# Attention with a top-two expert layer: 28 instead of 32 groups of row maxima ahead of the first window, and their transposes two steps later

## The chip, the cores and the metric

The kernel runs on one core of one Trainium2 chip (trn2). The metric is the device time of one execution in microseconds; the median of three runs stands for a kernel.

## The reference, cut to what matters

```python
xn = layernorm(x)                                   # x: 4 x 1024 x 128, float32
xp = xn + positions
Q, K, V = proj(Wq, bq), proj(Wk, bk), proj(Wv, bv)  # 16 heads of 8
logits = einsum('bhqd,bhkd->bhqk', Q, K) / scale * scale_matrix
out = einsum('bhqk,bhkd->bhqd', softmax(logits), V) @ Wo.T + bo
attn = layernorm_with_gamma_beta(xp + out)
mask = one_hot(top_k(softmax(xn @ gate_w + gate_b), 2)).sum(1)   # 8 experts, 2 per token
ffn = sum over experts e of mask[:, e] * (relu(xn @ w1[e] + b1[e]) @ w2[e] + b2[e])
return x + attn + ffn
```

The softmax is exact: each row of logits has its own maximum subtracted before the exponential.

## The kernel before, in words

Queries and keys are split into three bfloat16 parts each, so that six products of parts stand in 48 rows of a matmul and give float32 precision. The negated maximum of a query row, in three more parts, stands in three further rows of the same operand (QS), so the second product comes out with the maximum already subtracted and ACT only takes the exponential.

The work is cut into 16 units of four heads, and each unit into two halves of the queries: 32 **windows** (NW). A window w has eight steps (STEPS). In each step PE makes four tiles of logits (128 keys by 512 queries, `logits`), ACT takes their exponentials into `probs` (`exponentials`), and PE multiplies the previous step's with the values (`product`).

Ahead of that come the maxima. A **group** of 16 maxima (ITEMS) belongs to each window; one maximum is a product of 128 queries with 1024 keys (`max_half`, two matmuls into two PSUM banks, even ones into banks 0 and 1, odd ones into 2 and 3) and a reduction over it on DVE (`reduce_item`). When a group is read, DVE negates it (`negate`), PE turns it by a transpose into bank 2 (`turn_max`), ACT copies it to SBUF (`take_turned`), POOL splits it into three parts (`split_max`), and SP loads the parts into QS by six small transfers (`load_max`). The first product of window w waits for the six of its group. In the kernel before, window w makes the sixteen maxima of group w + 2, two in each step, so two whole groups (32 maxima) are made before window 0. The turn of group w + 1 stands in step 2 (`t == 1`) of window w. The next odd maximum needs bank 2, so it waits until ACT has copied the turned group.

Windows 6 to 29 also carry the expert layer (`FFN_FIRST`, `FFN_LAST`): in steps 1, 2, 3, 5, 6 and 7 (`FFN_STEPS`, counted there from 0) PE runs hidden or result matmuls of one block of 128 tokens. Steps 4 and 8 have none.

The order on each engine is written out by hand and every engine takes its instructions in that order. SP's queue has, per window, the stores of the last window's sums (`store_sums`), the tokens of a coming block (`load_blocks`), the six small loads (`load_max(w + 1)`), in even windows the 18 loads of a coming unit (`load_unit`), and in windows 8 and 17 the stores of a batch's parts (`store_parts`). `load_blocks(0)`, in window 4, waits until all 64 scatters of tokens to their experts' slots have landed. Before its loop over windows SP has `load_max(0)`, `store_parts(1)`, `load_max(1)`, `load_unit(2)` and four loads of rows of wo. POOL's queue has `split_max`, the copies of values (`stage_v`), the scatters (`rows_of`, in windows 0 to 4), split pieces of later batches (`split`), the placing of expert results and the gathering of weights (`place_results`, `load_weights`, together `ffn`), and adds for the rest of the layer.

Of the kernel before, what the change touches and what calls it, by code (L numbers as in the profile page):

```python
# [21 lines left out]
B, S, D = 4, 1024, 128  # L22
# [9 lines left out]
NW = NU * NC  # L32
# [6 lines left out]
RING = 4  # L39
HALF = UH * CH  # L40
ITEMS = U * NT // NC
LEAD = 2
# [45 lines left out]
def build(nc, x, rby, wqT, bq, wkT, bk, wvT, bv, woT, bo, gamma, beta, gate_w, gate_b, w1, b1T, w2, b2T,  # L88
          ident_in, freq, pos, rank_in, out):
    with ExitStack() as whole:  # L90
# [164 lines left out]
        PROJECT_STEP = 7  # L255
        CREDIT_RESULT = 1
# [105 lines left out]
        with ExitStack() as two:  # L362
# [128 lines left out]
            with nc.Block() as block:  # L491
                @block.sync
                def _(sp):
# [118 lines left out]
                    for w in range(1, NW - 1):  # L612
# [21 lines left out]
                        if w in SPLIT_IN:  # L634
                            store_parts(SPLIT_IN[w])

# [10 lines left out]
                def _(pe):  # L647
# [58 lines left out]
                    def max_wait(i, v, turned=None):  # L706

                        if i == 0:
                            pe.wait_ge(unit_in, (v >> 1) * (LOADS * 16) + (LOADS * 16 + CREDIT_UNIT))
                        if i == turned:  # L710

                            pe.wait_ge(maxT_ready, v + CREDIT_TURNED)

                        pe.wait_ge(item_read, v * ITEMS + (i - 1 + CREDIT_ITEM))

                    def max_half(i, at, c):

                        n = item_at(i)
# [8 lines left out]
                    def max_item(i, v, at, turned=None):  # L727

                        max_wait(i, v, turned)
                        for c in range(NC):  # L730
                            max_half(i, at, c)

                    def turn_max(v, items):


                        pe.wait_ge(max_ready, v + 1)
                        if items:
                            pe.wait_ge(item_read, (v + 1) * ITEMS + (items + CREDIT_ITEM))
                        nc.tensor.transpose(bank[0:ITEMS, TURNED, 0:P], neg_max[:], ident[:]).then_inc(max_turned, 1)
# [83 lines left out]
                    def pair(w, at, steps=(), after=(), i=None, ahead=True, items=True, turn=True, tail_of=None, behind=None):  # L823


                        ahead_at = (at + LEAD) % (2 * RING)
                        form = dict(steps=steps, after=after, wide=not items, after_narrow=turn)
                        if not items and turn:

                            pe.wait_ge(item_read, NW * ITEMS + CREDIT_ITEM)  # L830
# [6 lines left out]
                        for t in range(STEPS):  # L837
                            if items:
                                max_wait(2 * t, w + LEAD)
                            for c in range(NC):  # L840
                                if items:
                                    max_half(2 * t, ahead_at, c)
                                logits(w, at, t, c, **form)
                            if turn and t == 1:
                                turn_max(w + (LEAD - 1), 2 if items else 0)
                            if tail_of is not None and t == PROJECT_STEP:
                                pe.wait_ge(item_read, (w + LEAD) * ITEMS + (2 * t + CREDIT_ITEM))
# [10 lines left out]
                            if items:  # L858
                                max_wait(2 * t + 1, w + LEAD, turned=3)
                            for c in range(NC):  # L860
                                if items:
                                    max_half(2 * t + 1, ahead_at, c)
# [29 lines left out]
                    for i in range(ITEMS):  # L892
                        if i == 1:
                            pe.wait_ge(v_read, 1)
                        max_item(i, 0, 0)
# [18 lines left out]
                    assert LEAD == 2  # L914
                    pe.wait_ge(k_read, B + 1)
                    for i in range(ITEMS):
                        if i == 1:
                            pe.wait_ge(v_read, B)
                        max_item(i, 1, 1, turned=5)
                        if i == 3:  # L920
                            turn_max(0, 4)
# [959 lines left out]
```

## Time and profile before

| | us |
|---|---|
| median of three runs | 916.47 (916.23 to 918.14) |
| the profiled execution | 916.5 |
| its span, first to last instruction | 914.7 |
| PE busy | 833.5 |
| DVE busy | 732.7 |
| ACT busy | 688.7 |
| POOL busy | 443.7 |

The busy times are unions over the span, and matmul ends are modelled, so a busy PE isn't a PE at its peak. The span leaves out some 1.8 us that the device time has around it. Engines work side by side: a busy share alone tells no bound, a window's own timeline does.

### The profile page before, as it was taken

To read this page: it belongs to the slowest core of one execution; us is meant where nothing else is said; L and a number is where in the kernel's file an instruction comes from. 1 tells how busy PE (TensorE), PEld (TensorE's weight loads), DVE (VectorE), ACT (ScalarE), POOL (GpSimd) and SP (SyncE) were. 2 spreads that over 40 slices of the span, in tenths; PEclk is the share of its full clock that TensorE was granted. 3 is DMA by queue.
4 is the path that set the end of the run, shared out by engine and by line. 5 is a ranking of instruction groups with operands and counts; after the bars stand their busy time and mean duration, and the time that the engine had idled before them with its cause. 6 is when DMAs were issued, how large, how long until landed. Compare 5 with 4: busy or idle time off the path is not lost.

```text
span 914.7 us, 16360 instructions
## 1 busy us (share of the span) xinstructions
PE 833.5 (91%) x5643; PEld 318.1 (35%) x5643; DVE 732.7 (80%) x863; ACT 688.7 (75%) x1490; POOL 443.7 (49%) x662
## 2 busy tenths in 40 slices
PE   1789799899899999999999999999999999999974
PEld 1544111111243334343433344343344334434221
DVE  7858989899777798787777898787777897887276
ACT  2313278888788888788888888888888888888862
POOL 1030775765755545445745636365625436365501
PEclk9757679999999999999999999999999999999996
DMA  5358432312242544234342555233342624122263
GB/s 125 92 185 230 91 114 66 94 45 65 86 135 89 176 152 146 70 106 124 91 134 75 178 151 161 74 111 102 103 133 79 193 73 130 49 91 68 62 170 92
DMA packets 67999, 103.18 MB, mean 113 GB/s; under 512 B 12734, under 2 KB 43614, under 8 KB 67918
## 3 DMA queue, kind: packets, MB, share of 16 engines
q0 software_dynamic: 15520, 54.46, 19.4%
q1 hardware_dynamic: 50052, 46.68, 18.0%
q10 hardware_dynamic: 2346, 1.00, 0.5%
q8 instruction: 46, 0.75, 0.3%
q14 instruction: 35, 0.29, 0.1%
HBM read 75.03 MB, written 30.76 MB: 116 GB/s over the span
## 4 chain that ended last, share of the span: by engine, by line
POOL 31%; issue 31%; PE 13%; DMA 10%; ACT 6%; DVE 6%; SPq 2%; POOLq 1%; ACTq 0%; DVEq 0%
POOL slot_rows L1646 7%; POOL shared L1659 5%; DMA shared<-weight_rows,weight_row 4%; DMA y_rows<-shared 3%; POOL y_rows L1671 3%; PE bank L769 3%; ACT shared L1138 3%; PE bank L723 2%; POOL shared L1668 2%; DVE row_max L1317 2%; POOL VS L1629 2%; PE bank L794 2%; ACT shared L1119 2%; PE bank L806 1%; PE bank L669 1%
## 5 line engine op out<-in xcount | busy, mean ns | idle before, releaser
L1317 DVE TENSOR_REDUCE row_max<-bank 128x1 f32<-128x1024 f32 x512 | 615.0, 1220 | 143.2 <-PE bank L723 139.4
L1138 ACT ACTIVATE shared<-bank 128x512 f32<-128x512 f32 x1024 | 541.7, 611 | 104.6 <-PE bank L758 100.1
L723 PE MATMUL bank<-KS,QS 48*128 48x512 bf16 x1024 | 313.9, 397 | 21.9 <-DVE row_max L1317 10.5
L758 PE MATMUL bank<-QS,KS 51*128 51x512 bf16 x1024 | 319.6, 387 | 7.8 <-ACT shared L1138 1.4
L769 PE MATMUL bank<-shared,VS 128*32 128x512 f32 x2048 | 275.0, 609 | 1.2 <-ACT shared L1138 1.1
L723 PEld LDWEIGHTS bank<-KS,QS 48*128 48x128 bf16 x1024 | 60.6, 95 | 295.5 <-issue 139.6
L1629 POOL COPY VS<-V 128x32 f32<-128x32 f32 x128 | 25.2, 211 | 187.5 <-PE bank L769 187.2
L1659 POOL DMA_INDIRECT shared<-weight_rows,weight_row x72 | 69.8, 970 | 62.3 <-DMA shared<-weight_rows,weight_row 48.4
L758 PEld LDWEIGHTS bank<-QS,KS 51*128 51x128 bf16 x1024 | 70.8, 93 | 80.6 <-ACT shared L1138 65.7
L1119 ACT ACTIVATE shared<-bank,shared 128x128 f32<-128x128 f32 x288 | 82.4, 368 | 13.4 <-PE bank L794 13.4
L1671 POOL DMA_INDIRECT y_rows<-shared x72 | 73.4, 1020 | 33.2 <-POOL shared L1668 18.5
L1646 POOL DMA_INDIRECT slot_rows<-XN,slot x64 | 62.7, 980 | 51.6 <-DVE weight_row L1445 33.3
L806 PE MATMUL bank<-shared 128*128 128x128 f32 x576 | 83.2, 287 | 2.4
L794 PE MATMUL bank<-shared 128*128 128x128 f32 x576 | 83.4, 288 | 2.2 <-DMA shared<-weight_rows,weight_row 2.2
L794 PEld LDWEIGHTS bank<-shared 128*128 128x128 f32 x576 | 69.7, 191 | 30.3 <-issue 30.3
L806 PEld LDWEIGHTS bank<-shared 128*128 128x128 f32 x576 | 69.7, 191 | 21.4 <-ACT shared L1138 19.7
L769 PEld LDWEIGHTS bank<-shared,VS 128*32 128x32 f32 x2048 | 40.4, 108 | 92.3 <-issue 90.4
L1668 POOL TENSOR_TENSOR shared<-shared 128x128 f32<-128x128 f32 x72 | 32.6, 453 | 21.1 <-ACT shared L1130 20.3
L1130 ACT COPY shared<-bank 128x256 f32<-128x256 f32 x72 | 26.4, 366 | 15.3 <-PE bank L775 14.8
L1584 POOL TENSOR_TENSOR work<-work 128x1024 f32<-128x1024 f32 x3 | 7.1, 2375 | 50.0 <-PE bank L669 50.0
L661 PE MATMUL bank<-ident,XN 128*128 128x128 f32 x32 | 7.8, 425 | 20.6 <-DVE XN L1233 20.6
L1330 DVE RECIPROCAL work<-work 128x128 f32<-128x128 f32 x24 | 22.6, 943 | 0.0
(233 smaller groups left out, 501.2 us busy)
## 6 DMA issues: line engine op xcount, KB each, us to landing
slot_rows<-shared SPq DMA_DIRECT2D x1, 4644.0 KB, 15.3
shared<-slot_rows SPq DMA_DIRECT2D x24, 193.5 KB
attn_sums<-sums SPq DMA_DIRECT2D x120, 32.0 KB
q_parts_rows<-parts SPq DMA_DIRECT2D x24, 128.0 KB, 2.9
k_parts_rows<-parts SPq DMA_DIRECT2D x12, 256.0 KB, 4.1
KS<-k_parts_rows SPq DMA_DIRECT2D x32, 96.0 KB
QS<-max_parts SPq DMA_DIRECT2D x192, 2.0 KB
work<-attn_sums SPq DMA_DIRECT2D x6, 512.0 KB, 4.8
```

The costliest lines, as they stand in the source:

```text
L723: last = mm(bank[:, 2 * (i % 2) + c, :], QS[rows, q:q + P], KS[rows, k:k + CH], start=True, stop=True)
L758: mm(logits_bank(t, u, wide, steps), KS[rows, k:k + P], QS[rows, q:q + CH], start=True, stop=True).then_inc(tile_ready, 1)
L769: last = mm(bank[32 * u:32 * u + 32, 6, :], VS[:, t, u, :], probs[:, t % 2, turn_of(u), :], start=(t == 0), stop=(t == STEPS - 1))
L794: last = mm(tile_bank(n)[:, m * BLOCK:(m + 1) * BLOCK], WB[:, k, m * P:(m + 1) * P], YX[:, place(i, k, 1), BLOCK:2 * BLOCK], start=True, s ...
L806: last = mm(to[:, 0:D], HID[:, m, :], WB[:, k, F + m * D:F + (m + 1) * D], start=m == 0, stop=m == FT - 1)
L1119: last = nc.scalar.activation(HID[:, m, :], tile_bank(n)[:, m * BLOCK:(m + 1) * BLOCK], ACT.Relu, bias=WB[:, k, B1_AT + m:B1_AT + m + 1])
L1138: nc.scalar.activation(probs[:, t % 2, u, :], logits_bank(t, u, wide, steps), ACT.Exp).then_inc(tile_out, 1)
L1317: v_.tensor_reduce(row_max[:, half, n:n + 1], two_banks(2 * (i % 2)), AX_X, ALU.max).then_inc(item_read, 1)
L1646: pool.indirect_dma_start(out=slot_rows, out_offset=bass.IndirectOffsetOnAxis(ap=slot[:, s, t:t + 1], axis=0), in_=XN[:, t, :], in_offset= ...
L1659: pool.indirect_dma_start(out=WB[:, j % IN_WINDOW, :], out_offset=None, in_=weight_rows, in_offset=bass.IndirectOffsetOnAxis(ap=weight_row ...
L1668: ch.link(tt(rows, rows, WB[:, k, B2_AT:B2_AT + D], ALU.add))
L1671: pool.indirect_dma_start(out=y_rows, out_offset=bass.IndirectOffsetOnAxis(ap=XR[:, i % 4, k, D:D + 1].bitcast(U32), axis=0), in_=rows, in ...
```

## The change

Two numbers give the rest: `LEAD_ITEMS` = 16 + 12 maxima are made ahead in place of 2 x 16, and `TURN_STEP` = 3 puts the turn into step 4 (`t == 3`). Window w now ends group w + 1 in its steps 1 and 2, turns it in step 4, and makes the first twelve of group w + 2 in steps 3 to 8. Window 30 makes the last four. On SP `load_max(w + 1)` becomes the last thing of a window. On POOL `split_max` moves behind other work: in odd windows behind the expert block and the third `stage_v`, in even windows from 6 on behind the first expert block and the inverse roots, and the last group's split behind the loads of the last sums. DVE's side work keeps its distance to the maxima (its tables are counted 4 earlier).

```diff
-LEAD = 2
+LEAD_ITEMS = ITEMS + 12
...
+        TURN_STEP = 3
...
                         store_sums(w - 1)
                         if w + 2 > FFN_FIRST:
                             load_blocks(w + 2 - FFN_FIRST)
-                        load_max(w + 1)
-                        if w == NW - 2:
-                            sp.wait_ge(y_placed, SLOT_BLOCKS * 16)
-                            sp.wait_ge(xpb_ready, B)
-                            load_results(sp, 0)
                         if w + 2 == FFN_FIRST:
                             load_blocks(0)
...
                         if w in SPLIT_IN:
                             store_parts(SPLIT_IN[w])
+                        load_max(w + 1)
+                    sp.wait_ge(y_placed, SLOT_BLOCKS * 16)
+                    sp.wait_ge(xpb_ready, B)
+                    load_results(sp, 0)
...
                         for t in range(STEPS):
-                            if items:
-                                max_wait(2 * t, w + LEAD)
+                            m = first + 2 * t
+                            if m < end:
+                                max_wait(m)
                             for c in range(NC):
-                                if items:
-                                    max_half(2 * t, ahead_at, c)
+                                if m < end:
+                                    max_half(m, c)
                                 logits(w, at, t, c, **form)
-                            if turn and t == 1:
-                                turn_max(w + (LEAD - 1), 2 if items else 0)
+                            if t == TURN_STEP and w + 1 < NW:
+                                turn_max(w + 1, min(m, end))
...
-                                if turn and t == 1 and u == 1:
-                                    take_turned(w + (LEAD - 1))
+                                if t == TURN_STEP and u == 1 and w + 1 < NW:
+                                    take_turned(w + 1)
...
                     def unit(u, start_of=None, end_of=None):
-                        split_max(2 * u + 1)
                         if u == NU - 2:
                             add_bias(LAST)
+                        if 2 * u < len(ROWS) - 4:
+                            split_max(2 * u + 1)
                         first_rows(2 * u)
                         split_in(2 * u)
                         ffn(2 * u, 0)
                         if end_of is not None:
                             inverse_roots(end_of)
                             normalise(end_of, 0)
+                        if 2 * u >= len(ROWS) - 4:
+                            split_max(2 * u + 1)
                         ffn(2 * u, 1)
...
                         stage_v(u + 1, 0)
                         stage_v(u + 1, 1)
-                        split_max(2 * u + 2)
-                        first_rows(2 * u + 1)
-                        split_in(2 * u + 1)
+                        if 2 * u + 1 >= len(ROWS) - 4:
+                            first_rows(2 * u + 1)
+                            split_in(2 * u + 1)
                         ffn(2 * u + 1, 0)
...
                         for t in range(2, STEPS):
                             stage_v(u + 1, t)
+                            if t == TURN_STEP - 1:
+                                split_max(2 * u + 2)
+                                if 2 * u + 1 < len(ROWS) - 4:
+                                    first_rows(2 * u + 1)
+                                    split_in(2 * u + 1)
...
-                    split_max(NW - 1)
 
                     pool.wait_ge(sums_stored, (NW - NC) * (U * 16) + CREDIT_SUMS)
...
+                    split_max(NW - 1)
                     pool.wait_ge(v_staged, NU * STEPS)
+                    pool.wait_ge(y_placed, SLOT_BLOCKS * 16)
                     load_results(pool, 1)
```

The first place is SP's queue in window 4 (attn_sums<-sums is `store_sums`, QS<-max_parts `load_max`, shared<-slot_rows `load_blocks`, KS and QS from k_parts_rows and q_parts_rows `load_unit`). Before:

```order
L543 DMA attn_sums<-sums 2x8x512 [waits sums_stored,sums_out]
L543 DMA attn_sums<-sums 2x8x512 x3
L533 DMA QS<-max_parts 1x8x128 [waits max_in,maxT_parts]
L533 DMA QS<-max_parts 1x8x128 x5
L557 DMA shared<-slot_rows 128x3x129 [waits rows_placed]
L516 DMA KS<-k_parts_rows 24x2048 [waits unit_in,av_done]
```

With the change:

```order
L544 DMA attn_sums<-sums 2x8x512 [waits sums_stored,sums_out]
L544 DMA attn_sums<-sums 2x8x512 x3
L558 DMA shared<-slot_rows 128x3x129 [waits rows_placed]
L517 DMA KS<-k_parts_rows 24x2048 [waits unit_in,av_done]
L523 DMA QS<-q_parts_rows 24x1x1024 x2
```

The six loads that stood between the stores and `load_blocks(0)` now come after `load_blocks(0)` with its wait for the scatters and after all 18 loads of the unit.

The second place is SP's queue at the end of window 8 with the change (L240 and L250 are the stores of `store_parts(2)`):

```order
L523 DMA QS<-q_parts_rows 8x1024 x2
L240 DMA q_parts_rows<-parts 16x8x512 [waits q_parts]
L240 DMA q_parts_rows<-parts 16x8x512 x5
L250 DMA k_parts_rows<-parts 16x8x1024 [waits k_parts]
L250 DMA k_parts_rows<-parts 16x8x1024 x2
L534 DMA QS<-max_parts 1x8x128 [waits max_in,maxT_parts]
L534 DMA QS<-max_parts 1x8x128 x5
```

Before, the six loads for window 9 stood ahead of the unit's loads and of these stores.

The third place is PE in an expert window around the turn (bank<-KS,QS is `max_half`, bank<-QS,KS `logits`, bank<-shared,VS `product`, L739 and L738 the turn). Before, in step 2, with the block's result matmuls (L806, L775) behind it:

```order
L739 MATMUL bank<-ident,neg_max 16x128 [waits item_read,max_ready]
L806 MATMUL bank<-shared 128x128 [waits tile_out]
L806 MATMUL bank<-shared 128x128 x3
L775 MATMUL bank<-ident,shared 128x128
L723 MATMUL bank<-KS,QS 128x512 [waits item_read,maxT_ready]
```

With the change, in step 4:

```order
L757 MATMUL bank<-QS,KS 128x512 [waits tile_out]
L738 MATMUL bank<-ident,neg_max 16x128 [waits item_read,max_ready]
L723 MATMUL bank<-KS,QS 128x512 [waits item_read,maxT_ready]
L757 MATMUL bank<-QS,KS 128x512 [waits tile_out]
L723 MATMUL bank<-KS,QS 128x512
```

The odd maximum that waits for ACT's copy now follows the turn directly, with no expert matmul between them.

## Rows read from the trace of the kernel before

**Rows 1.** The page: busy times, and one group with idle time and its releaser.

```profile
PE 833.5 (91%) x5643; PEld 318.1 (35%) x5643; DVE 732.7 (80%) x863; ACT 688.7 (75%) x1490; POOL 443.7 (49%) x662
L794 PE MATMUL bank<-shared 128*128 128x128 f32 x576 | 83.4, 288 | 2.2 <-DMA shared<-weight_rows,weight_row 2.2
```

**Rows 2.** Timeline 84 to 125 us: start, duration, engine, line, operation, idle before it.

```profile
100.41 14.12 DVE L1317 TENSOR_REDUCE row_max<-bank 128x1 f32<-128x1024 f32 x12 [1.52 <-PE bank L723]
...
113.66 0.58 PE L758 MATMUL bank<-QS,KS 51*128 51x512 bf16 x1
...
114.34 2.07 ACT L1138 ACTIVATE shared<-bank 128x512 f32<-128x512 f32 x4 [7.36 <-PE bank L758]
```

**Rows 3.** Chain of waits that ended last: start, duration, what.

```profile
108.66 1.71 DMA QS<-max_parts
...
874.02 10.46 DMA XN<-y_rows
```

**Rows 4.** Timeline of ACT and PE in window 20, steps 2 to 4.

```profile
605.33 0.24 ACT L1093 COPY maxT<-bank 16x128 f32<-16x128 f32 x1
...
609.91 3.05 ACT L1138 ACTIVATE shared<-bank 128x512 f32<-128x512 f32 x6
...
605.62 0.39 PE L723 MATMUL bank<-KS,QS 48*128 48x512 bf16 x1 [0.26 <-ACT maxT L1093]
...
606.16 1.06 PE L769 MATMUL bank<-shared,VS 128*32 128x512 f32 x8
...
611.87 1.06 PE L769 MATMUL bank<-shared,VS 128*32 128x512 f32 x8
```

**Rows 5.** Timeline of PE in window 3, step 2.

```profile
182.49 0.39 PE L723 MATMUL bank<-KS,QS 48*128 48x512 bf16 x1 [0.92 <-DVE row_max L1317]
```

**Rows 6.** Timeline of SP's queue in window 0.

```profile
121.87 4.59 SPq L533 DMA_DIRECT2D QS<-max_parts  x6
...
136.42 2.71 SPq L607 DMA_DIRECT2D ones<-wo  x4
```

**Rows 7.** Timeline of SP's queue in windows 3 and 4.

```profile
181.36 2.51 SPq L543 DMA_DIRECT2D attn_sums<-sums  x4
...
201.98 2.51 SPq L543 DMA_DIRECT2D attn_sums<-sums  x4
206.91 4.00 SPq L533 DMA_DIRECT2D QS<-max_parts  x6
218.35 0.40 SPq L557 DMA_DIRECT2D shared<-slot_rows  x1
218.85 0.38 SPq L516 DMA_DIRECT2D KS<-k_parts_rows  x1
```

**Rows 8.** Timeline of POOL in windows 4 and 5 (first and last scatter; the train).

```profile
207.04 1.00 POOL L1646 DMA_INDIRECT slot_rows<-XN,slot  x1 [0.16 <-issue]
...
216.02 0.97 POOL L1646 DMA_INDIRECT slot_rows<-XN,slot  x1 [0.30 <-issue]
...
231.02 2.35 POOL L1686 TENSOR_TENSOR X<-X,beta_row 128x1024 f32<-128x1024 f32 x1
...
240.03 1.02 POOL L1659 DMA_INDIRECT shared<-weight_rows,weight_row  x1 [0.15 <-issue]
```

**Rows 9.** Timeline of POOL in window 20: the end of roots and centring.

```profile
617.78 1.90 POOL L1721 TENSOR_TENSOR work<-work,mean_var 128x1024 f32<-128x1024 f32 x1
```

**Rows 10.** Timeline of SP's queue in windows 8 to 10.

```profile
298.45 2.51 SPq L543 DMA_DIRECT2D attn_sums<-sums  x4
...
320.08 4.12 SPq L240 DMA_DIRECT2D q_parts_rows<-parts  x6
324.24 3.29 SPq L250 DMA_DIRECT2D k_parts_rows<-parts  x3
...
348.52 2.51 SPq L543 DMA_DIRECT2D attn_sums<-sums  x4
```

**Rows 11.** Busy time by stretch: length, PE, PEld, DVE, ACT, POOL busy, granted clock, DMA share, GB/s.

```profile
888.60:895.30 6.70, 5.29 (x24) 2.25 (x24) 6.56 (x18) 2.07 (x4) 0.62 (x3) 0.50 0.49 140
```

More of the change, by code:

```diff
@@ L821, in project, with pair @@
                         last.then_inc(proj_ready, 1)
[L823 to L830, printed above, removed]
+                    def pair(w, at, steps=(), after=(), i=None, ahead=True, wide=False, tail_of=None, behind=None):
+                        first, end = LEAD_ITEMS + w * ITEMS, NW * ITEMS
+                        form = dict(steps=steps, after=after, wide=wide, after_narrow=wide)
+                        if wide:
+                            pe.wait_ge(item_read, end + CREDIT_ITEM)
                         def last_product(t):
@@ L894, in _ @@
                             pe.wait_ge(v_read, 1)
-                        max_item(i, 0, 0)
+                        max_item(i)
                         if i == 1:
@@ L928, in _ @@
                                  tail_of=b if i == 1 else None)
-                    for w in range(TAIL(B - 2), NW - LEAD):
+                    for w in range(TAIL(B - 2), NW - 2):
                         window(w, tail_of=B - 2 if w == TAIL(B - 2) + 1 else None)
-                    assert banks_back(steps_of(NW - LEAD - 1)) == 2
+                    assert banks_back(steps_of(NW - 2)) == 2
                     def project_others(h):
@@ L965, in behind @@
                             project_last(0, 1)
-                    pair(NW - 2, (NW - 2) % (2 * RING), after=steps_of(NW - 3), items=False)
-                    pair(NW - 1, (NW - 1) % (2 * RING), items=False, turn=False, behind=behind)
+                    pair(NW - 2, (NW - 2) % (2 * RING), after=steps_of(NW - 3))
+                    pair(NW - 1, (NW - 1) % (2 * RING), wide=True, behind=behind)
                     product(NW - 1, STEPS - 1, ())
@@ L1130, in take_results, with exponentials @@
                         nc.scalar.copy(YX[:, place(i, k), cols], tile_bank(n)[:, cols]).then_inc(tile_out, 1)
-                    def exponentials(w, steps=(), i=None, ahead=True, wide=False, turn=True, project_of=None):
+                    def exponentials(w, steps=(), i=None, ahead=True, wide=False, project_of=None):
                         for t in range(STEPS):
@@ L1170, in _ @@
                     window(TAIL(B - 2) + 1, project_of=B - 2)
-                    for w in range(TAIL(B - 2) + 2, NW - LEAD):
+                    for w in range(TAIL(B - 2) + 2, NW - 1):
                         window(w)
-                    for w in range(NW - LEAD, NW):
-                        exponentials(w, wide=True, turn=w == NW - LEAD)
+                    exponentials(NW - 1, wide=True)
                     act.wait_ge(av_done, NW * STEPS + CREDIT_AV)
```

102 lines of the change are left out of this document (40 added, 62 removed).

## The prediction

> **What bounds the kernel now.** I read the page's busy times first, then the timeline of single windows on PE, ACT and DVE, then SP's and POOL's queues in order of time, last the chain of waits at the end. PE is busy for 91% of the span, DVE for 80%, POOL for 49% [rows 1]. In plain windows (0 to 5) DVE sets the pace, two maxima a step at 14.12 / 12 = 1.18 us or a little more each [rows 2]; the windows follow each other every 20.62 us (181.36 to 201.98, the sums' stores, one set a window) [rows 7]. In windows 6 to 29 the expert work fills PE: two windows in 50.07 us (298.45 to 348.52), 25.03 each [rows 10]. No window waits for its maxima's rows today: those of window 5 are issued from 206.91 to 210.91, in the first half of window 4 [rows 7]. The change moves this hand-over later, so I ask of each window when the six loads at the end of it now land.
>
> **The start: 3.2 us gained.** Twelve reads run from 100.41 to 114.53 and end the 32nd maximum; the 28th is read after eight of them, at 109.8 [rows 2]. But the first product also needs the rows of group 0, which land at 108.66 + 1.71 = 110.37 [rows 3]. From product to exponential pass 0.68 (113.66 to 114.34), so window 0 starts at 111.1 for 114.34 [rows 2]. The four maxima are not saved: they are made in window 30.
>
> **The turn in step 4.** In a plain window the move is neutral: PE waits 0.92 us for the copy in step 2 [rows 5], and nothing differs in step 4. In the 24 windows with expert work it isn't. There step 2 has expert matmuls to run while ACT copies, and PE stands for only 0.26 us [rows 4]. Step 4 has none. Its exponentials come back to back: six from 609.91 in 3.05 us, 0.49 apart, so the second of step 4 starts at 611.38, and the copy behind it, at 611.87, ends 0.24 later, at 612.11. The odd pair then starts at 612.16, its product 0.54 later (605.62 to 606.16), at 612.70 for 611.87: 0.8 lost [rows 4]. Less the 0.26 I take 0.5 a window; bounds 0 (expert slack takes it all) and 0.8.
>
> **The rows that come late.** On SP the six loads (4.0 us; the last lands 1.71 after its issue, that is 1.1 after the six; 0.7 to the exponential, so 1.8 in all) now stand behind load_unit (18 loads; 126.46 to 136.42, 10.0 us [rows 6]), and in windows 4 and 8 behind more. Offsets are from a window's first exponential, read from ACT's timeline: 137.13, 199.26, 219.88, 294.60 and 600.68 for windows 1, 4, 5, 8 and 20. A step is one of a window's eight (step 2 is t = 1, step 4 is t = 3).
>
> Window 1: POOL ends the first split in window 0 at about 123.9 (three steps of 2.5 to 3.5 us, the turn, 2 us of split; before 121.87). From there SP never rests: 4.6 for six loads, 10.0 for unit 2, 2.7 for the four rows of wo [rows 6], 2.5 for sums [rows 7], 10.0 for unit 3, 4.0 for six loads: 157.8, exponential at 159.6. Window 2 would be due at 111.1 + 22.8 + 20.6 = 154.5: **5.1 late**.
>
> Window 4: the turn is done two steps later than in step 2, 3.8 + 2 x 2.46 = 8.7 into the window (the copy ended just before 182.49, 3.8 after the first exponential of its window, 2.7 before the sums' store at 181.36 [rows 5, 7]). Split to 10.75. Behind it POOL has the last eight scatters, 207.04 to 217.0 or 10.0 us [rows 8], to 20.8; load_blocks(0) waits for all scatters and went 1.35 after the last, 0.5 with its issue [rows 7, 8]: 22.7. Then unit 5 (10.1 from 218.85), 32.8, the six loads, 36.8, plus 1.8: 38.6 for 20.6, **18.0 late**. This is the largest term, and each part of it is a row.
>
> Window 5: stage_v's second copy, 9.0 in before, comes at 9.0 - 0.8 (the turn of step 2) + 2.6 (half clock, below) = 10.8; behind it POOL's train of beta, four split pieces and a weight load, 231.02 to 241.05 or 10.0 us [rows 8], now stands before the split: 20.9, split 23.1, loads 27.1, next exponential 28.9, for 22.1 before: 6.8, of which **4.2 late**. Window 6 gets back the 2.2 that PE waits for the first weights there [rows 1]. Window 7 by the same train, shorter: 0.9.
>
> Window 8: the sums' four stores end 6.4 in [rows 10]; load_blocks, load_sums and load_sums' new wait for those stores to land I put at 2.7 (an estimate; bounds 1.3 and 4); unit 7 to 19.1; store_parts(2) takes 7.45 (320.08 to 327.53) [rows 10]: 26.6; six loads 30.6; exponential 32.4 for 25.0: **7.4 late**. Windows 12, 20 and 28: inverse roots and centring now precede the split; they end 19.0 into window 20 (619.68) [rows 9], so split 21.0, loads 25.1, exponential 26.9 for 25.5. 1.4 there, 2.8 for the three. The other even windows hold: unit loads end at 16.9, six loads 20.9, 22.7 for 25.5. Together 5.1 + 18.0 + 4.2 + 0.9 + 7.4 + 2.8 = 38.4.
>
> By the Trainium skill, DMA: Bandwidth & Descriptors, section Anatomy of one DMA — SWDGE (gpsimd) path, a transfer has a fixed cost of about 2.0 us where the row shows 1.71; by it each of the eight late windows is 0.3 later and the sum 2.3 higher, an estimate from the page; I keep the row.
>
> **The clock.** A stall of 5 us or more leaves PE idle. In the tail PE waits for DVE's adds of the results; after that wait the granted clock was 0.50, which is 1.2 of 2.4 GHz, for 6.7 us, in which PE was busy for 5.29 us [rows 11]; at full clock that work is half, so about 2.6 us lost. Four stalls (before windows 2, 5, 6, 9): 10.4. Bounds 0 and 3.35 (half of 6.7) each.
>
> **The end.** Before, the results' loads landed at 874.02 + 10.46 = 884.48 and the rest followed [rows 3]. Window 30 now turns last maxima in step 4, and both results' loads stand behind that split: 2 us later on POOL's queue, 5 on SP's. They share bandwidth, so I take 2; bounds 0 and 5.
>
> **Sum:** -3.2 + 38.4 - 2.2 + 10.4 + 11 (22 windows at 0.5; in 7 and 8 lateness rules) + 2 = 56.4, on the profiled execution's 916.5: 972.9, or 973. That execution equals the median of the runs shown, 916.47. A change under 0.2% (1.8 us) can't be told from none.
>
> **Rivals.** (a) Half clock doesn't follow the short stalls, and the turn hides in expert work: 973 - 10.4 - 11 = 952. For it: step 2 hides the copy today; against: step 4 has no expert matmul. Chance 0.15. (b) More windows are late: the other 17 windows from 10 on miss by about 1 us, POOL's scatter and weight waits now being ahead of the split: 990. For it, margins of 2.8; against, these waits end by 13 us. Chance 0.15. (c) The loads overtake: the window's rows come in time although they stand last, because SP's waits and issues are not what delays them; the turn alone is left, 916.5 - 3.2 + 12 + 2 = 927. Against it: unit 5's first load went at 218.85, right behind load_blocks(0) at 218.35, nothing overtook it [rows 7]. Chance 0.04. (d) Not slower: POOL's queue, not PE, sets the end (the expert results must all be placed), so PE's stalls are slack and only the earlier start shows: 913.3. It decides if POOL has no idle time to give; but it is busy for 443.7 of 914.7 us [rows 1]. Chance 0.02. That the moved order isn't built is excluded: the order of instructions shows it.
>
> **The numbers.** My forecast has 0.64. Its own range comes from the bounds: turn -11 to +7, clock -10 to +3, window 8 -1.4 to +1.3, end -2 to +3; not all at one end, so 957 to 986. To leave out no more than 2 in 10, with (a) and most of (b): 951 to 990. Faster 0.02 (d), same 0.01, slower 0.97.
>
> **What would show it.** After: first exponential near 111; a gap of some 18 us before window 5 on PE, DVE and ACT alike, and 5 to 7 before windows 2, 6 and 9, with SP issuing unit loads through them and the clock at 0.50 behind them; PE standing 0.8 before the odd pair of step 4 in expert windows. If window 5 starts without a gap, the SP term is wrong; if windows 10 to 29 keep 25.0, the turn's.

## The result and the profile after

The changed kernel takes 999.23 us (median of four runs, 996.33 to 1002.92) against 916.7 beside it: a ratio of 1.0904, 95% interval 1.0864 to 1.0944. That is slower, as forecast, but by 82.5 us where 56 were forecast, outside the range. The profiled execution took 997.06 us, its span is 995.2 (914.7 before), so 80.5 us are to be explained.

The page of the change: PE's busy share fell from 91% [rows 1] to 85%, and two groups carry idle time (after the bars: idle time ahead of them and what ended most of it).

```profile
PE 847.6 (85%) x5643; PEld 320.3 (32%) x5643; DVE 743.2 (75%) x863; ACT 693.5 (70%) x1490; POOL 442.8 (44%) x662
L757 PE MATMUL bank<-QS,KS 51*128 51x512 bf16 x1024 | 323.7, 397 | 63.1 <-DMA QS<-max_parts 54.7
L723 PE MATMUL bank<-KS,QS 48*128 48x512 bf16 x1024 | 322.7, 403 | 35.8 <-ACT maxT L1093 24.0
```

The logits stand 54.7 us for the maxima's rows (L757), and the maxima 24.0 us for ACT's copy of the turn (L723; 6.1 us in all in the kernel before). The first exponential now comes at 109.96 (timeline of ACT), 4.38 earlier than in [rows 2].

SP's queue in window 4, which begins at 200.80, answers to [rows 7], and PE's logits behind it:

```profile
203.51 2.50 SPq L544 DMA_DIRECT2D attn_sums<-sums  x4
223.00 0.40 SPq L558 DMA_DIRECT2D shared<-slot_rows  x1
223.50 0.38 SPq L517 DMA_DIRECT2D KS<-k_parts_rows  x1
...
233.26 4.42 SPq L534 DMA_DIRECT2D QS<-max_parts  x6
```

```profile
238.81 0.61 PE L757 MATMUL bank<-QS,KS 51*128 51x512 bf16 x1 [17.49 <-DMA QS<-max_parts]
```

The six loads end 36.9 into the window (36.8 forecast), and the window takes 38.71 (38.6 forecast). PE stands for 17.49 us in one piece.

Window 8 begins at 321.66; its SP queue answers to [rows 10]:

```profile
326.65 2.51 SPq L544 DMA_DIRECT2D attn_sums<-sums  x4
329.27 0.38 SPq L558 DMA_DIRECT2D shared<-slot_rows  x1
335.98 0.82 SPq L564 DMA_DIRECT2D work<-attn_sums  x2
336.90 0.34 SPq L517 DMA_DIRECT2D KS<-k_parts_rows  x1
...
346.71 3.96 SPq L240 DMA_DIRECT2D q_parts_rows<-parts  x6
350.71 1.89 SPq L250 DMA_DIRECT2D k_parts_rows<-parts  x3
352.71 4.14 SPq L534 DMA_DIRECT2D QS<-max_parts  x6
```

Between the issue of `load_blocks` (ended at 329.65) and the sums' first load (335.98) SP stands for 6.33 us: that is the wait of `load_sums` for the stores issued at 326.65 to land. From the end of the stores' issue to the unit's first load pass 7.74 us (329.16 to 336.90), where the forecast had 2.7. The same wait is 4.63 us in window 16 and 4.62 in window 24.

In window 20 (661.73 on) the loads are only a little late, and still PE stands. The chain of waits, then POOL's and PE's timelines:

```profile
685.62 0.62 SPq L534
686.24 0.05 issue
686.28 4.66 DMA QS<-max_parts
690.94 0.05 issue
```

```profile
684.87 0.97 POOL L1636 DMA_INDIRECT shared<-weight_rows,weight_row  x1 [0.31 <-ACT shared L1138]
```

```profile
690.99 0.61 PE L757 MATMUL bank<-QS,KS 51*128 51x512 bf16 x1 [3.51 <-DMA QS<-max_parts]
```

The last load, 2 KB, takes 4.66 us to land where [rows 3] had 1.71. One of POOL's weight gathers (592 KB) was issued at 684.87, among the six loads.

In a plain expert window the turn looks as forecast. PE, then ACT, in step 4 of window 11 (416.72 on), to be read beside [rows 4]:

```profile
426.63 0.28 PE L738 MATMUL bank<-ident,neg_max 128*16 128x128 f32 x1
427.85 0.39 PE L723 MATMUL bank<-KS,QS 48*128 48x512 bf16 x1 [0.94 <-ACT maxT L1093]
```

```profile
425.65 2.07 ACT L1138 ACTIVATE shared<-bank 128x512 f32<-128x512 f32 x4
427.56 0.24 ACT L1093 COPY maxT<-bank 16x128 f32<-16x128 f32 x1
```

ACT's copy waits for the exponentials ahead of it, and PE stands 0.94 us between turn and maximum.

The clock behind the stalls, by stretches (length, PE, PEld, DVE, ACT, POOL busy, granted clock, DMA share, GB/s): the first 5.5 us of window 5, the first step of windows 9 and 21, and the second of 9.

```profile
239.50:245.00 5.50, 5.50 (x29) 1.13 (x26) 3.80 (x4) 4.36 (x9) 0.00 (x0) 0.63 0.02 4
360.31:366.10 5.79, 5.79 (x25) 2.25 (x24) 2.43 (x2) 3.75 (x9) 0.00 (x0) 0.50 0.01 3
366.10:369.60 3.50, 3.50 (x27) 1.42 (x25) 3.12 (x3) 2.52 (x6) 0.21 (x1) 0.95 0.08 28
691.69:697.50 5.81, 5.81 (x25) 2.25 (x24) 2.43 (x2) 3.77 (x9) 0.07 (x1) 0.50 0.34 102
```

Steps 1 and 2 of window 9 take 5.81 and 3.49 us instead of 3.67 and 3.00: 2.6 us lost at 0.50, the lower of the two levels. In window 5, where DVE and not PE sets the pace, the first step takes 3.76 for 2.58, so the same costs 1.18. Window 21 shows it behind a stall of only 3.51 us.

The 80.5 us by terms. Lengths are from first exponential to first exponential; "late" is what the eighth step of a window takes beyond that of before, "clock" what the first two steps take beyond 5.04 (plain) or 6.67 (expert).

| term | forecast | measured |
|---|---|---|
| start, with window 0 | -3.2 | -5.2 |
| late: windows 1, 4, 5, 7 | 28.2 | 5.5 + 18.1 + 5.2 + 1.8 = 30.6 |
| late: window 8 | 7.4 | 11.4 |
| late: 12, 20, 28 | 2.8 | 2.9 + 4.1 + 0.8 = 7.8 |
| late: 13, 16, 24 | 0 | 1.25 + 3.85 + 4.37 = 9.5 |
| half clock | 4 x 2.6 = 10.4 in 2, 5, 6, 9 | 6.6 in 2, 5, 6, 9; 10.0 in 8, 13, 17, 21, 25: 16.5 |
| turn | 22 x 0.5 = 11 | 22 x 0.48 = 10.6 (25.51 for 25.03) |
| wait for weights in 6, and rest | -2.2 | -0.8 |
| end (windows 30, 31, tail) | 2 | 0.2 |

At the start of window 10 the profile stood 43.8 us behind; the excess arises in windows 10 to 29, where 12.8 were forecast and 36.5 came. That the sum up to window 10 agrees (41.6 forecast) is partly luck: window 8 was 4.0 us later than forecast, the start gained 2.0 more, and the half clock of windows 2, 5, 6, 8 and 9 together took 7.9 where 10.4 were forecast.

### The profile page after: what moved, and what is told of

It is laid out like the page before. It is cut to its first block, busy times and chain, and to the rows that moved or that the text cites. A ratio compares the mean times of both kernels' runs of the same rounds, so it can differ in the third digit from the quotient of the medians.

```text
span 995.2 us, 16362 instructions
## 1 busy us (share of the span) xinstructions
PE 847.6 (85%) x5643; PEld 320.3 (32%) x5643; DVE 743.2 (75%) x863; ACT 693.5 (70%) x1490; POOL 442.8 (44%) x662
## 4 chain that ended last, share of the span: by engine, by line
issue 31%; POOL 20%; PE 20%; DMA 12%; ACT 6%; SPq 5%; DVE 5%; POOLq 0%; ACTq 0%; DVEq 0%
PE bank L768 6%; DMA shared<-weight_rows,weight_row 5%; PE bank L723 4%; POOL shared L1636 4%; DMA y_rows<-shared 3%; ACT shared L1138 3%; SPq L534 2%; DMA QS<-max_parts 2%; PE bank L793 2%; DVE row_max L1315 2%; POOL y_rows L1648 2%; PE bank L757 2%; POOL shared L1645 2%; POOL VS L1606 2%; PE bank L805 2%
## 5 line engine op out<-in xcount | busy, mean ns | idle before, releaser
L757 PE MATMUL bank<-QS,KS 51*128 51x512 bf16 x1024 | 323.7, 397 | 63.1 <-DMA QS<-max_parts 54.7
L723 PE MATMUL bank<-KS,QS 48*128 48x512 bf16 x1024 | 322.7, 403 | 35.8 <-ACT maxT L1093 24.0
L768 PE MATMUL bank<-shared,VS 128*32 128x512 f32 x2048 | 281.9, 623 | 0.7 <-ACT shared L1138 0.7
L723 PEld LDWEIGHTS bank<-KS,QS 48*128 48x128 bf16 x1024 | 60.5, 96 | 316.8 <-issue 154.0
L1606 POOL COPY VS<-V 128x32 f32<-128x32 f32 x128 | 25.6, 210 | 263.1 <-PE bank L768 262.1
L757 PEld LDWEIGHTS bank<-QS,KS 51*128 51x128 bf16 x1024 | 69.6, 95 | 125.2 <-DMA QS<-max_parts 56.8
L1119 ACT ACTIVATE shared<-bank,shared 128x128 f32<-128x128 f32 x288 | 82.1, 368 | 18.1 <-PE bank L793 18.1
L793 PE MATMUL bank<-shared 128*128 128x128 f32 x576 | 89.3, 302 | 0.0
L805 PE MATMUL bank<-shared 128*128 128x128 f32 x576 | 83.4, 288 | 4.0
L793 PEld LDWEIGHTS bank<-shared 128*128 128x128 f32 x576 | 74.9, 203 | 30.9 <-issue 30.9
L805 PEld LDWEIGHTS bank<-shared 128*128 128x128 f32 x576 | 69.7, 191 | 30.4 <-ACT shared L1138 16.2
L1130 ACT COPY shared<-bank 128x256 f32<-128x256 f32 x72 | 26.7, 371 | 17.2 <-PE bank L774 16.5
L661 PE MATMUL bank<-ident,XN 128*128 128x128 f32 x32 | 7.8, 425 | 20.7 <-DVE XN L1231 20.7
L1099 ACT COPY sums<-bank 128x512 f32<-128x512 f32 x31 | 18.8, 606 | 7.6 <-PE bank L768 7.5
```

The lines of the kernel that those rows point to most:

```text
L723: last = mm(bank[:, 2 * (i % 2) + c, :], QS[rows, q:q + P], KS[rows, k:k + CH], start=True, stop=True)
L757: mm(logits_bank(t, u, wide, steps), KS[rows, k:k + P], QS[rows, q:q + CH], start=True, stop=True).then_inc(tile_ready, 1)
L768: last = mm(bank[32 * u:32 * u + 32, 6, :], VS[:, t, u, :], probs[:, t % 2, turn_of(u), :], start=(t == 0), stop=(t == STEPS - 1))
L793: last = mm(tile_bank(n)[:, m * BLOCK:(m + 1) * BLOCK], WB[:, k, m * P:(m + 1) * P], YX[:, place(i, k, 1), BLOCK:2 * BLOCK], start=True, s ...
L805: last = mm(to[:, 0:D], HID[:, m, :], WB[:, k, F + m * D:F + (m + 1) * D], start=m == 0, stop=m == FT - 1)
L1119: last = nc.scalar.activation(HID[:, m, :], tile_bank(n)[:, m * BLOCK:(m + 1) * BLOCK], ACT.Relu, bias=WB[:, k, B1_AT + m:B1_AT + m + 1])
```

## The experiments

The theory after this reading: SP's order makes windows 1, 4, 8, 16 and 24 late, POOL's order the others, the turn costs 0.48 us in expert windows, and what the forecast missed is how slowly small transfers land beside POOL's weight gathers. The rival: landing is slow by itself, or the turn's step doesn't matter. Window lengths of the profiled executions, in us (11 is an undisturbed expert window):

| window | before | change | e1 | e2 | e3 | e7 | e4 | e5 | e6 | e8 |
|---|---|---|---|---|---|---|---|---|---|---|
| 1 | 20.62 | 26.14 | 20.63 | 26.18 | 26.53 | 26.20 | 26.16 | 20.63 | 20.63 | 20.64 |
| 4 | 20.62 | 38.71 | 20.63 | 38.70 | 38.70 | 38.70 | 37.86 | 20.63 | 20.63 | 20.64 |
| 6 | 27.26 | 27.09 | 27.44 | 27.40 | 27.43 | 27.23 | 27.55 | 32.15 | 30.55 | 28.31 |
| 8 | 25.03 | 38.65 | 27.24 | 31.79 | 31.82 | 31.93 | 40.34 | 26.60 | 26.42 | 24.80 |
| 11 | 25.11 | 25.51 | 25.51 | 25.51 | 25.51 | 25.53 | 24.84 | 25.53 | 24.84 | 24.80 |
| 13 | 25.03 | 28.95 | 26.87 | 28.22 | 25.51 | 25.65 | 29.30 | 25.53 | 24.83 | 24.80 |
| 16 | 25.03 | 30.48 | 29.61 | 28.25 | 25.70 | 26.67 | 29.62 | 26.65 | 27.39 | 24.80 |
| 20 | 25.04 | 29.97 | 29.66 | 30.27 | 25.51 | 25.88 | 28.85 | 25.87 | 28.07 | 24.80 |
| 24 | 25.03 | 30.04 | 25.67 | 25.67 | 26.20 | 25.75 | 29.84 | 25.70 | 26.44 | 24.80 |

**e1_sp_order: SP's order of before.**

```diff
                         if w + 2 > FFN_FIRST:
                             load_blocks(w + 2 - FFN_FIRST)
+                        load_max(w + 1)
...
                             store_parts(SPLIT_IN[w])
-                        load_max(w + 1)
```

> The change, with one thing undone: on SP the six loads of a window's maxima stand again where they stood before, right behind load_blocks, ahead of the unit loads, load_sums and store_parts. The turn and POOL's order stay as in the change. Theory (SP's order makes windows 1, 4, 8, 16 and 24 late): their lengths go from 26.1, 38.7, 38.7, 30.5 and 30.0 us to about 20.6, 20.6, 25.5, 25.5 and 25.5, together 46 us, and the half clock behind these stalls (2 to 2.6 us each, in windows 2, 5, 9, 17, 25) goes with them: 999 - 46 - 11 = 942 us, 936 to 952. Windows 5, 7, 12, 13, 20, 21 and 28, where POOL's order is late, stay as they are within 1 us. Rival (the landing of the loads beside POOL's weight gathers is what is late, whatever the order): windows 16 and 24 keep at least 28, window 8 at least 32, and the time stays above 960.

It took 950.38 us (one run), within what the theory expected. Windows 1 and 4 are back at 20.63, and 8 and 24 lose 11.4 and 4.4 us; 8 stays at 27.24, not 25.5. PE's wait for the maxima's rows shrinks, as its waits show (us in all, times, longest):

```profile
PE bank L757 <- DMA QS<-max_parts: 17.0, 8, 4.4
```

Those left are POOL's late windows (20 at 29.66). They did not stay within 1 us, as expected: 5, 12, 13 and 21 became 1.3 to 2.1 us shorter, 28 became 1.3 longer, and window 9 came 2.25 late, with a longer window 10 (30.83 for 28.28) behind it. Window 16 kept 29.61, the rival's number, but not for its reason: the last load was issued 9.2 us ahead of the next window. Its step 3 is 1.0 us longer by another wait (below, e6), and its steps 4 and 5 take 4.88 and 4.72 us for 3.37 and 3.27 in the change, at a granted clock of 0.60 and 0.69.

**e2_sums_behind: the new wait alone.**

```diff
-                        if w % (NG * NC) == 0:
-                            load_sums(w // (NG * NC) - 1)
...
                         load_max(w + 1)
+                        if w % (NG * NC) == 0:
+                            load_sums(w // (NG * NC) - 1)
```

> The change, with load_sums alone moved: it stands behind the six loads of the window, so its wait for the sums' stores to land no longer holds anything else on SP in windows 8, 16 and 24. Theory (that wait, 6.3, 4.6 and 4.6 us in the trace of the change against at most 2 in the prediction, is the missing part of windows 8, 16 and 24): window 8 goes from 38.7 to 32 to 33, windows 16 and 24 from 30.5 and 30.0 to 25.5 to 26.5, and the half clock of windows 17 and 25 goes: 999 - 6 - 4.5 - 4 - 4 = 980 us, 976 to 985. Rival (the stores' landing is slow because the whole DMA system is, and the six loads meet the same): window 8 stays above 36, 16 and 24 above 28.5, time above 990. A second rival: the numerators, now landing later, hold POOL's divide and with it the next split, and window 9 or 10 grows by what window 8 loses.

It took 978.92 us (one run): 18.1 us less than the profiled execution of the change, by moving two loads and their wait. Window 8 takes 31.79 and 24 takes 25.67, about as expected, and window 9 didn't grow (26.74 for 28.13), so neither rival holds. Window 16 takes 28.25, more than expected, though it hands over in time: step 3 is 1.0 longer for the reason that e6 shows, and steps 4 and 5 ran at a granted clock of 0.74 and 0.85. The wait of `load_sums` is a term of its own, and the largest that the forecast mis-sized.

**e3_no_gather and e7_quarter_gather: why things land late.** The first drops the gathers after the first three blocks, so that PE waits for those three alone; the second cuts the later gathers to a quarter of their bytes and keeps every issue and wait. Neither leaves the right weights in place for the later blocks.

```diff
-                        pe.wait_ge(block_weights_in, block_of(w, k) * 16 + 16)
+                        pe.wait_ge(block_weights_in, min(block_of(w, k) * 16 + 16, IN_WINDOW * 16))
...
-                        if j >= SLOT_BLOCKS:
+                        if j >= IN_WINDOW:
                             return
```

```diff
-                            out=WB[:, j % IN_WINDOW, :], out_offset=None, in_=weight_rows,
+                            out=WB[:, j % IN_WINDOW, 0:WC if j < IN_WINDOW else PART], out_offset=None,
+                            in_=weight_rows if j < IN_WINDOW else weight_rows.rearrange("r (q c) -> (r q) c", c=PART),
```

> The change without POOL's weight gathers after the first three blocks: all later blocks use the weights of the first three, so the values are not those of the reference; order and waits of everything else are kept. POOL also saves each gather's issue and its wait for the gather before. Theory (the 592 KB gathers on the same DMA engines delay the small stores and loads): the sums' wait of 6.3, 4.6 and 4.6 us in windows 8, 16 and 24 falls to 1.5 to 2.5, the 3.2 to 4.8 us from the end of the six loads' issue to the exponential fall to 1.8 to 2.2, windows 8, 16, 24 go to 31 to 34, 25.5 to 26.5 and 25.5 to 26.5, windows 12, 13, 20, 21, 25 to 25.5 to 27: 965 us, 958 to 975. Rival (the landing takes that long of itself, for instance because of the queue's own earlier transfers): these waits stay within 0.5 us of what they are, and the time stays above 985.

> The change with POOL's weight gathers after the first three blocks cut to a quarter of their bytes (148 KB for 592), so the values are not those of the reference; every issue, wait and order on POOL and SP is that of the change. Theory (what delays the small stores and loads is the gathers' bytes on the DMA engines that all share): the wait of load_sums falls from 6.3, 4.6 and 4.6 to 2.5 to 3.5 us, the time from the end of the six loads to the exponential to 1.7 to 2.3 us where it binds; windows 16 and 24 at 25.5 to 27; 961 to 972 us in all, near the 961.4 without gathers. Rival (it is the gathers' number, their issue on POOL and POOL's waits, not their bytes): load_sums' wait stays above 4, the loads' landing above 3, and the time above 980.

They took 961.36 and 962.18 us (one run each): a quarter of the bytes is as good as none, so it is the bytes and not the number of gathers or their issue. SP's queue in window 8 with the quarter, and the chain of waits at its end:

```profile
323.67 2.51 SPq L544 DMA_DIRECT2D attn_sums<-sums  x4
326.29 0.38 SPq L558 DMA_DIRECT2D shared<-slot_rows  x1
329.29 0.82 SPq L564 DMA_DIRECT2D work<-attn_sums  x2
```

```profile
349.27 1.71 DMA QS<-max_parts
```

The wait of `load_sums` is 2.62 us for 6.33 (2.45 and 2.33 in windows 16 and 24), and the last load of window 8 lands in 1.71, the figure of [rows 3], where the change had 4.66 in window 20 and, in window 8, 3.46 from the end of the issue to the exponential (1.83 here). The bytes act a second way: POOL's own queue waits less for the gather before (change, then quarter):

```profile
POOL shared L1636 <- DMA shared<-weight_rows,weight_row: 55.5, 25, 4.3
```

```profile
POOL shared L1638 <- DMA shared<-weight_rows,weight_row: 3.8, 8, 1.0
```

so that the split of window 20 ends 19.1 into the window, for 21.1. By the Trainium skill, DMA: Bandwidth & Descriptors, section Issuing engines are not separate DMA queues, transfers started by SP and by GpSimd run on the same 16 DMA engines and interleave; e7 agrees, with 2.62 us for 6.33.

**e4_turn_step3: the turn beside expert matmuls.**

```diff
-        TURN_STEP = 3
+        TURN_STEP = 2
...
-                            if t == TURN_STEP - 1:
+                            if t == 2:
                                 split_max(2 * u + 2)
```

> The change with the turn one step earlier, in the third step of a window, where PE has expert matmuls to run, and POOL's split at its place in the queue. Theory (in the fourth step there is no expert matmul to cover ACT's copy: 0.5 us in each of some 22 windows, 25.51 for 25.03): the plain expert windows 10, 14, 18, 22, 26 go back to 25.0 to 25.1, 999 - 11 = 988 us, 984 to 991; the late windows stay as they are, apart from 4, where split and all behind it come 2.5 earlier (some 2 us). Rival (the step that the turn stands in doesn't matter, 0.48 is what later maxima cost): windows 10, 14, 18 keep 25.5 and the time stays within 996 to 1001.

995.92 us (four runs, 990.14 to 997.98), ratio to before 1.0869 (1.0833 to 1.0905): the time expected was missed, though the mechanism is there. Undisturbed windows (11, 19, 23, 27) take 24.84, less than the 25.03 of before. But 14, 18 and 22, which were expected to go back, didn't: 14 and 15 take 0.6 more than in the change, 22 takes 0.45 more. In window 15 the six loads end 22.4 into the window, for 22.2, and a window that is 0.7 shorter leaves them less slack. And step 3 of windows 8, 16, 20, 24 and 28 takes 4.71 to 7.33 us instead of 3.30, which is e6's matter.

**e5_both_orders: both queues' orders mended.** SP as in e1; on POOL:

```diff
                         ffn(2 * u, 0)
+                        if 2 * u >= len(ROWS) - 4:
+                            split_max(2 * u + 1)
                         if end_of is not None:
                             inverse_roots(end_of)
                             normalise(end_of, 0)
-                        if 2 * u >= len(ROWS) - 4:
-                            split_max(2 * u + 1)
...
                         stage_v(u + 1, 1)
-                        if 2 * u + 1 >= len(ROWS) - 4:
-                            first_rows(2 * u + 1)
-                            split_in(2 * u + 1)
+                        stage_v(u + 1, 2)
+                        split_max(2 * u + 2)
+                        first_rows(2 * u + 1)
+                        split_in(2 * u + 1)
                         ffn(2 * u + 1, 0)
...
-                        for t in range(2, STEPS):
+                        for t in range(3, STEPS):
                             stage_v(u + 1, t)
-                            if t == TURN_STEP - 1:
-                                split_max(2 * u + 2)
...
```

> The change with both orders undone or bettered: on SP the six loads stand right behind load_blocks as before, and on POOL the split of a window's maxima stands ahead of the inverse roots (even windows) and, in odd windows, right behind the third copy of V, ahead of scatters, split pieces, result rows and weight gathers. The turn stays in the fourth step. Theory (all late windows come from these two orders, what is left is the turn's 0.48 us in the expert windows and the earlier start): no window of 10 to 28 above 25.6 (28.3 for 10, 18, 26), windows 4, 5, 8 at 20.6, 22, 25.5; 916.5 - 4.4 + 24 x 0.48 = 924 us, 920 to 930. Rival (moving POOL's split ahead pushes its gathers and result rows back, and PE then waits for weights or rows): windows of 26 to 28 us show up without any wait for the maxima's rows, and the time is 935 to 950.

929.58 us (928.25 to 931.5), ratio 1.0146 (1.0122 to 1.017), within what was expected. PE's waits for the maxima's rows are down to one of 2.0 us. Windows 8 and 16 are 1.1 above 25.53 and 20 is 0.3, where at most 25.6 was expected. Window 6 takes 4.9 more than before: its step 1 takes 9.92 for 5.91, and PE stands for 4.29 us of it until a weight gather lands. POOL issues the first weight gathers behind the split there, which fits the rival, in one window.

**e6_both_turn3: both orders, turn in step 3.** As e5, with `TURN_STEP = 2` and POOL's split one copy of V earlier.

> As the kernel with both orders mended, and the turn in the third step, where PE has expert matmuls to run (POOL's split then one copy of V earlier). Theory: expert windows take the 24.84 us that the turn in the third step showed in undisturbed windows, against 25.03 before, the start keeps its 4.4, no window is late: 916.5 - 4.4 - 18 x 0.2 = 909 us, 906 to 914, faster than before. Rival (POOL's earlier wait for the turn holds result rows and gathers behind it, or the start's gain is lost at the end): 915 to 930.

918.02 us (916.4 to 920.21), ratio 1.0017 (1.0004 to 1.003): the rival's time, though not for its reason, and the expected gain isn't there. Most windows take 24.84, but 8, 16, 20, 24 and 28 lose 1.6 to 3.2 us in step 3, and window 6 loses 3.6 there. DVE, then POOL, then PE in step 3 of window 16:

```profile
501.48 2.73 DVE L1321 TENSOR_SCALAR neg_max<-row_max 128x16 f32<-128x16 f32 x1
```

```profile
501.02 2.17 POOL L1671 TENSOR_TENSOR XP<-XN,pe_ 128x1024 f32<-128x1024 f32 x1
503.14 1.03 POOL L1593 CAST parts<-angles 128x1024 bf16<-128x1024 f32 x1
504.25 2.13 POOL L1595 TENSOR_TENSOR parts<-angles,parts 128x1024 bf16<-128x1024 f32 x1
```

```profile
504.26 0.28 PE L738 MATMUL bank<-ident,neg_max 128*16 128x128 f32 x1 [2.50 <-DMA shared<-weight_rows,weight_row]
```

The negation of 16 numbers a row takes 2.73 us instead of 0.17. It starts while the first of these POOL instructions runs and ends at 504.21, 0.04 behind the end of the second, and the turn follows 0.05 later. (PE's row names a weight gather, but the turn waits for no weights; in windows 6, 8, 20, 24 and 28, too, it starts 0.05 to 0.06 us behind the end of the negation.) Where the turn stands in step 4, the maxima behind the negation come late instead, which is the longer step 3 of window 16 in the change, e1, e2 and e7 (4.24 to 4.26 us for 3.21).

**e8_no_negate: no negation on DVE.**

```diff
-                        pe.wait_ge(max_ready, v + 1)
                         pe.wait_ge(item_read, read + CREDIT_ITEM)
-                        nc.tensor.transpose(bank[0:ITEMS, TURNED, 0:P], neg_max[:], ident[:]).then_inc(max_turned, 1)
+                        nc.tensor.transpose(bank[0:ITEMS, TURNED, 0:P], row_max[:, v % 2], ident[:]).then_inc(max_turned, 1)
...
-                        nc.scalar.copy(maxT[:], bank[0:ITEMS, TURNED, 0:P]).then_inc(maxT_ready, 1)
+                        nc.scalar.activation(maxT[:], bank[0:ITEMS, TURNED, 0:P], ACT.Copy, scale=-1.0).then_inc(maxT_ready, 1)
...
-                        negate(v, v % 2)
```

> Both orders mended and the turn in the third step, with one thing more: VectorE no longer negates the 16 maxima into neg_max. TensorE turns row_max itself, and ScalarE's copy of the turned maxima multiplies by -1. In the kernel without this edit the negation takes 1.76 to 2.73 us instead of 0.17 in windows 8, 16, 20, 24 and 28, and 2.43 in window 6, and PE stands in step 3 of these windows, which take 4.9 to 6.9 us instead of 3.3. Theory (VectorE's negation waits there for a long instruction of POOL; without it step 3 is 2.5 to 3.3 again): windows 8, 16, 24, 28 at 24.8 to 25.3, window 20 at 24.8 to 25.5, window 6 about 2 to 3 shorter: 918 - 1.6 - 2.4 - 3 - 1.6 - 1.7 - 2.5 = 905 us, 902 to 909, over 0.8% faster than before. Rival (VectorE's next instruction, or ScalarE's copy, meets the same wait and the turn comes no earlier): these windows keep 26.4 to 28 us and the time stays at 914 to 920.

909.70 us (907.04 to 911.08), ratio 0.9916 (0.9892 to 0.994): faster than the kernel before, by a little less than expected. In the same place of window 16 the turn now goes ahead while POOL's instruction runs:

```profile
499.40 0.28 PE L737 MATMUL bank<-ident,row_max 128*16 128x128 f32 x1
```

```profile
498.72 2.18 POOL L1667 TENSOR_TENSOR XP<-XN,pe_ 128x1024 f32<-128x1024 f32 x1
```

Windows 8, 16, 20 and 24 take 24.80, 28 takes 25.08, and the rival's 26.4 to 28 are gone. What kept it from 905 are windows 9 (26.92) and 17 (28.14). In 17 the chain runs through the sums' loads (513.65 to 520.07) to the divisors that DVE works among its maxima; PE stands 1.96 us for the maximum behind them, and the next step ran at a granted clock of 0.65.

## Why the prediction was wrong, step by step

- **The start** held, on the good side: 111.1 forecast for the first exponential, 109.96 measured. Window 0 was also 0.8 shorter.
- **Windows 1 and 4** held to 0.5 us, and e1 shows the cause: with SP's order of before both are as before. This was the largest term, and rival (c), in which the loads overtake, is out.
- **Windows 5 and 7** held within 1 us (5.2 and 1.8 late for 4.2 and 0.9); their cause, POOL's train ahead of the split, fits e5, where both are gone. In window 5 the agreement is partly luck: the split ended 20.7 into the window and not 23.1, and from the loads to the exponential passed 2.8 us and not 1.8.
- **The failed step** is the pricing of landings. "load_blocks, load_sums and load_sums' new wait for those stores to land I put at 2.7 (an estimate; bounds 1.3 and 4)": it measured 7.7 in window 8, outside the bounds. And "The other even windows hold: unit loads end at 16.9, six loads 20.9, 22.7 for 25.5" left this wait out altogether for windows 16 and 24, where `load_sums` also stands: the loads ended at 26.5 and 26.8. e2 shows the price of this one wait with its two loads: 18.1 us. Windows 12, 13, 16, 20, 24 and 28 were 17.3 us late in all, where 2.8 were forecast, and the half clock behind 12, 16, 20 and 24 took 8.6 more. That is 23.1 of the 24.1 us by which the profiled execution missed the forecast; the other misses cancel.
- **The 1.8 us from the six loads to the exponential**, taken from the 1.71 of one row [rows 3], held in windows 1 and 4 (2.0 and 1.8), which have no gathers beside them. In windows 7 to 24 it was 3.1 to 4.8 where the loads were late. e7 brings it back to 1.8 in window 8. With it windows 12, 20 and 28 cost 7.8 for 2.8 (the forecast worked out 1.4 for window 20 alone; no row stands behind 2.8 for the three, where three times 1.4 is 4.2); window 12's loads ended at 24.9, where 25.1 were forecast, so POOL's part was right there. Window 13, which was not forecast late, had its split end at 21.8 with full gathers and at 19.6 with a quarter.
- **The fixed cost**: by the Trainium skill, DMA: Bandwidth & Descriptors, section Anatomy of one DMA — SWDGE (gpsimd) path, a transfer that GpSimd issues has a fixed cost of about 2.0 us. The six loads are SP's; a row showed 1.71 for them, and e7 shows 1.71 again in a quiet stretch. The miss lies in the longer landings beside the gathers.
- **The clock**: 2.6 behind a long stall is what window 9 shows. In windows 2 and 5 it was 1.2, since DVE sets the pace there, and in 6 it was 1.6: 6.6 for the four, where 10.4 were forecast. It came in nine windows, not four, since PE waits of 1.8 (window 7, in two pieces) to 3.8 us were followed by a lower clock too (0.50 to 0.65 in the first steps of 8, 13, 17, 21 and 25). Together 16.5 for 10.4.
- **The turn** held: 0.48 forecast as 0.5. Step 2 is 0.29 shorter and step 4 is 0.77 longer (3.27 for 2.50), as worked out from [rows 4]; e4 shows that it is the step: 24.84 in the third.
- **Window 6's wait for weights** went as forecast (no idle time ahead of the expert matmuls is left on the page of the change), but half clock filled its place. **The end** was put at 2 and was 0.2.
- Of the rivals, (b) came nearest in time (990) and rightly placed the further lateness from window 10 on. Its cause, POOL's waits ahead of the split, was only a part of it, beside the wait of `load_sums` and the landings. Not 17 windows were late by 1 us, but six by 0.8 to 4.4, with half clock behind four. (a) and (d) are out: the half clock followed shorter stalls too, and the turn and the stalls showed in full in the time.

What stays open: how the delay in windows 12 to 28 divides between the loads' own landing and POOL's longer waits was only read from e7's trace (split 2.0 earlier in window 20), since one edit took both. The lower clock did go with the short stalls: in e1, where windows 16 and 24 hand over in time, 17 and 25 take 25.51 (26.84 and 28.10 in the change). Why steps 4 and 5 of window 16 ran at a lower clock in e1 and e2 and at 1.00 in the change was not followed.

## What to carry to other kernels

A small load's latency from a quiet stretch isn't its latency in another stretch: before a load is put last in a window, look at what large transfers run beside it there, and take the price from that stretch. A wait on stores put into the middle of an in-order queue has to be priced at every window in which it stands, with all that is queued behind it. And margin counts more than the mean: two orders that used up the slack of the six loads cost some 70 us (999.23 against 929.58), and putting the loads and the split ahead again (e5), with the turn beside expert matmuls and off DVE (e8), turned the same idea into 0.8% gained. How much of that the earlier start gives (110.38 for 114.34) and how much the shorter expert windows (24.80 for 25.03) was not run apart.

## What the runs showed of the hardware

- 2 KB loads landed in 1.71 us in a quiet stretch [rows 3] and in 1.90 in window 1 of the change (155.45), which has no gathers. Beside gathers of 592 KB they took 2.66 to 4.66 us (263.61, 466.55, 686.28, 905.88), and 6.37 beside the loads of the results at the end (949.73). With gathers of 148 KB they landed in 1.71 (349.27) and 2.11 us (317.16) in e7.
- A DVE instruction of 0.17 us (128x16, SBUF to SBUF) took 2.73 us while two POOL instructions ran back to back, and 1.76 to 2.43 in windows 6, 8, 20, 24 and 28 (e6). DVE's maxima, which read PSUM, kept 1.21 to 1.23 us in the same stretch. By the Trainium skill, SBUF — State Buffer, section Who interferes with whom, DVE contends with GpSimd for a shared pair of ports in modes that use two ports, which tensor_scalar can enter: whoever issues first holds the pair for its whole instruction and the other stands, while tensor_reduce on trn2 never contends. e6 agrees: in windows 8, 20, 24 and 28 the negation ended 0.04 us behind a POOL instruction that had begun 0.44 to 0.46 us ahead of it, though in 6 and 16 it stood through a second POOL instruction too, which began after it. That the ports are the reason was not tested apart; e8 shows the way round, with no negation on DVE.
- The granted clock was 0.50 for the first step of a window behind a PE wait of 3.51 us (691.69 to 697.50), as it was behind one of 10.79 us in window 8 (360.31 to 366.10). Behind two waits of 0.38 and 1.38 us in window 7 it was 0.65 (321.66 to 326.52).
